# One-core embedding, attention and mixture-of-experts tower: attention sums taken before the value projection, residual and second bias folded into one product

**Trace summary.** How to read it: one execution, slowest core, us unless ns; L and a number is a source line. 1 busy time by engine, 2 the same in 40 slices (tenths; PEclk the granted TensorE clock), 3 DMA queues, 4 the chain that set the end, 5 groups by cost and what they waited for, 6 DMA issues and landing times.

```text
span 156.9 us, 2446 instructions
## 1 busy us (share of the span) xinstructions
PE 134.3 (86%) x795; PEld 76.2 (49%) x795; DVE 101.8 (65%) x378; ACT 62.0 (40%) x132; POOL 41.7 (27%) x53
## 2 busy tenths in 40 slices
PE   0998894799999999999979699999899898899720
PEld 0985562588767562473912366572345222322320
DVE  3987566647989889969654978957967114620342
ACT  2114353043533226656326065442762625651500
POOL 4877785001620002220000400001930700000370
PEclk9999999699999999999999999999999999999975
DMA  4577847950000156000046600026620046600011
GB/s 104 119 221 219 233 146 198 312 215 4 0 0 0 58 170 183 5 2 0 13 138 206 191 0 0 8 59 200 205 78 0 8 130 206 215 22 0 0 59 46
DMA packets 7904, 15.58 MB, mean 99 GB/s; under 512 B 1732, under 2 KB 2500, under 8 KB 7876
## 3 DMA queue, kind: packets, MB, share of 16 engines
q1 hardware_dynamic: 6416, 10.51, 21.5%
q0 software_dynamic: 1280, 4.72, 10.4%
q10 hardware_dynamic: 196, 0.21, 0.5%
HBM read 14.77 MB, written 0.66 MB: 98 GB/s over the span
## 4 chain that ended last, share of the span: by engine, by line
PE 43%; DMA 18%; issue 17%; POOL 12%; DVE 5%; ACT 2%; SPq 1%; DVEq 0%; POOLq 0%
PE bank L638 10%; PE bank L650 8%; DMA win<-gate_rows 8%; POOL win L264 8%; PE bank L567 5%; DMA win<-in_emb,window_at 5%; PE bank L600 5%; DMA gate_rows<-gates_t 3%; POOL ln_rstd L271 3%; PE bank L549 2%; PE bank L643 2%; DVE gated L1019 2%; PE bank L616 2%; DMA out<-y_out 1%; PE bank L657 1%
## 5 line engine op out<-in xcount | busy, mean ns | idle before, releaser
L416 ACT ACTIVATE hidden<-bank 128x512 f32<-128x512 f32 x64 | 34.3, 600 | 33.8 <-PE bank L638 29.1
L638 PE MATMUL bank<-gated,w_sb 64*128 64x512 f32 x128 | 34.8, 626 | 3.8 <-DVE gated L1019 2.7
L271 POOL TENSOR_TENSOR ln_rstd<-ln_var,minus_half 128x4 f32<-128x4 f32 x12 | 13.5, 1123 | 90.9 <-DVE ln_var L918 90.9
L1019 DVE TENSOR_TENSOR gated<-win,z_t 128x512 f32<-128x512 f32 x30 | 20.5, 700 | 15.0 <-DMA win<-gate_rows 14.9
L650 PE MATMUL bank<-hidden,ffn_raw 128*64 128x512 f32 x128 | 29.7, 600 | 0.0
L638 PEld LDWEIGHTS bank<-gated,w_sb 64*128 64x128 f32 x128 | 11.8, 185 | 17.8 <-DVE gated L1019 10.5
L264 POOL DMA_INDIRECT win<-in_emb,window_at x16 | 16.8, 1051 | 5.7 <-issue 4.5
L650 PEld LDWEIGHTS bank<-hidden,ffn_raw 128*64 128x64 f32 x128 | 8.3, 136 | 19.0 <-issue 13.0
L600 PEld LDWEIGHTS bank<-hv,probs 128*128 128x128 f32 x128 | 14.6, 192 | 1.4 <-issue 1.4
L600 PE MATMUL bank<-hv,probs 128*128 128x65 f32 x128 | 15.0, 275 | 0.2
L549 PE MATMUL bank<-ident,win 128*128 128x128 f32 x64 | 10.4, 289 | 4.7 <-DMA win<-in_emb,window_at 4.6
(11 more groups left out here) (121 smaller groups left out, 176.6 us busy)
## 6 DMA issues: line engine op xcount, KB each, us to landing
win<-gate_rows SPq DMA_DIRECT2D x60, 128.0 KB, 3.0
ffn_raw<-in_ffn_cols SPq DMA_DIRECT2D x1, 544.0 KB, 10.9
last_sb<-in_last_rows SPq DMA_DIRECT2D x2, 260.0 KB, 6.7
w_sb<-in_w SPq DMA_DIRECT2D x1, 512.0 KB, 9.9
out<-y_out SPq DMA_DIRECT2D x4, 128.0 KB, 2.0
win<-in_emb,window_at POOLq DMA_INDIRECT x16, 4.0
turned_raw<-in_turned_small ACTq DMA_DIRECT2D x1, 176.5 KB, 3.5
conv_w<-in_conv_chunks SPq DMA_DIRECT2D x1, 160.0 KB, 2.8
```

Of the source, the lines that this page charges most:

```text
L271: pool.tensor_tensor(t["rstd"][:, :], t["var"][:, :], minus_half[:, :], ALU.pow).then_inc(rstd_made[n], 1)
L416: act.activation(hidden[:, 2 * (n % HIDDEN_PAIRS) + a, :], up_banks[2 * (n % 2) + a][:, :], ACT.Relu).then_inc(hidden_made, 1)
L638: nc.tensor.matmul(up_banks[2 * (n % 2) + a][:, :], w1_sb[half, pair, :], gated[half, pair, :], start=True, stop=True).then_inc(up_ps, 1)
L1019: nc.vector.tensor_tensor(gated[:, pair, :], gate_rows_now, z2_t[b % 2][:, :], ALU.mult).then_inc(gated_made, 1)
```

**Old kernel.**

- median of 3 runs: 159.37 us (158.44 to 163.05)
- the profiled execution, its time: 158.73 us
- its span in the trace: 156.9 us, granted TensorE clock 0.971
- TensorE busy: 134.3 us, 86% of the span
- VectorE, ScalarE, GpSimd busy: 101.8 us, 62.0 us, 41.7 us
- TensorE's attention products (L600): 128 passes, 15.0 us
- first products into `down_bank` (L643, L644): 8 passes each, 4.3 us each, overlapping

**Task.**

```python
idx = clip(x[..., None] + arange(-4, 5), 0, VOCAB - 1)
h = einsum('btkh,ohk->bto', emb[idx], W) + b             # nine rows for each token
z = layernorm(h)
v = z @ attn_W                                            # graph attention
e = (v @ a1)[:, :, None] + (v @ a2)[:, None, :]
h = h + elu(softmax(where(e > 0, e, 0.01 * e)) @ v)
z = layernorm(h)
topk_vals, topk_idx = top_k(z @ gate_w + gate_b, 2)
hid = relu(einsum('bsh,ehf->bsef', z, w1) + b1)
expert_out = einsum('bsef,efh->bseh', hid, w2) + b2
moe = sum(softmax(topk_vals)[..., None] * take(expert_out, topk_idx), axis=2)
h = h + layernorm(z + moe) * gamma + beta
```

**Patch.** Attention: `zv` holds the normalised input z1 (63 columns, not projected) times the key factor, and that factor in column 63. It is the stationary operand, and `probs` moves, 512 columns at a time; the four key tiles accumulate in the two halves of `bank_b`, two in each. ScalarE copies that bank to `sums_t`, and four products with `att_w` (the matrix with its last row taken off the others, and a column that picks the denominator, both stacked twice so that the halves add) give what `att_ps` held before. The projection keeps one column in the place of 65.

Residual and second bias: GpSimd copies z2 into the columns 64 to 127 of `gates` ahead of their transposes, and one stationary block `first_w` (b2 in rows 0 to 15, the z2 rows in 64 to 127) makes both terms, 256 tokens into each half of `down_bank`, now in between the expert products.

Also, the gathers run in plain order, the late weight loads wait for a later gather, the rotation of `w1` is in two parts, and the pieces of all engines stand in another order.

```diff
-                act.activation(hv[b % 2][:, :, H:H + 1], f2_diff[b % 2][:, :].unsqueeze(2), ACT.Exp, scale=ALPHA).then_inc(exp_v_made, 1)
+                act.activation(zv[b % 2][:, :, ONE:H], f2_diff[b % 2][:, :].unsqueeze(2), ACT.Exp, scale=ALPHA).then_inc(exp_v_made, 1)
...
+            def copy_sums(b):
+                act.wait_ge(sums_ps, b + 1)
+                act.activation(sums_t[:, :], bank_b[:, :], ACT.Copy).then_inc(sums_made, 1)
...
-                    last = nc.tensor.matmul(small_nh(b)[:, q, :], z[0:H, q * PARTS:(q + 1) * PARTS], wh, start=True, stop=True)
-                last.then_inc(h_ps, 1)
+                    last = nc.tensor.matmul(f2_cols(b)[:, q:q + 1], z[0:H, q * PARTS:(q + 1) * PARTS], wf[0:H, 1, 0:1], start=True, stop=True)
+                last.then_inc(f2_cols_ps, 1)
...
-                    for i in range(TILES):
-                        last = nc.tensor.matmul(att_ps[:, i, :], probs[:, j, i * PARTS:(i + 1) * PARTS], hv[b % 2][:, j, :],
...
+                    a = j % 2
+                    last = nc.tensor.matmul(bank_b[a * H:(a + 1) * H, :], zv[b % 2][:, j, :], probs[:, j, :], start=(j < 2), stop=(j >= 2))
+                last.then_inc(sums_ps, 1)
+
+            def weigh_sums(b):
+                pe.wait_ge(sums_made, b + 1)
+                for q in range(TILES):
+                    last = nc.tensor.matmul(att_ps[:, q, :], sums_t[:, q * PARTS:(q + 1) * PARTS], att_w[:, :], start=True, stop=True)
+                last.then_inc(att_done, 1)
...
             def turn_gates(b):
                 pe.wait_ge(gates_made, b + 1)
+                pe.wait_ge(z2_kept, b + 1)
...
-            def begin_down(b):
-                if b > 0:
-                    pe.wait_ge(moe_made, b)
-                nc.tensor.matmul(down_bank[0:H, :], unfold[:, :], z2_t[b % 2][0:H, :], start=True, stop=False)
-                nc.tensor.matmul(down_bank[H:2 * H, :], b2_rows[H:2 * H, :], gates_t[b % 2][H:2 * H, :], start=True, stop=False)
+            def add_first_rows(b):
+                for a in range(2):
+                    now = slice(a * SEQ // 2, (a + 1) * SEQ // 2)
+                    nc.tensor.matmul(down_bank[a * H:(a + 1) * H, now], first_w, gates_t[b % 2][:, now], start=False, stop=False)
...
+            def keep_z2(b):
+                pool.wait_ge(z2_made, b + 1)
...
+                pool.tensor_copy(gates[:, :, H:2 * H], z2[b % 2][:, :, 0, :]).then_inc(z2_kept, 1)
...
-                nc.vector.tensor_tensor(hv[n][:, :, 0:H], small_nh(b)[:, :, 0:H], hv[n][:, :, H:NH].to_broadcast([PARTS, TILES, H]),
-                                        ALU.mult).then_inc(hv_made, 1)
+                nc.vector.tensor_tensor(zv[n][:, :, 0:ONE], z1[n][:, :, 0, 0:ONE], zv[n][:, :, ONE:H].to_broadcast([PARTS, TILES, ONE]),
+                                        ALU.mult).then_inc(zv_made, 1)
...
-            sp.wait_ge(gathered[2][TILES - 1], 16)
+            sp.wait_ge(gathered[3][1], 16)
...
             gather(1, 2)
+            gather(1, 3)
             gather(2, 0)
-            gather(1, 3)
             gather(2, 1)
+            gather(2, 2)
             gather(2, 3)
-            gather(3, 1)
             pool.wait_ge(const_made, 3)
             inverse_deviation(0, 0)
-            gather(2, 2)
             gather(3, 0)
+            gather(3, 1)
             gather(3, 2)
             gather(3, 3)
```

More of the change, by code:

```diff
@@ L26, in tower @@
     NH = H + 1
+    QUARTER = PARTS // 4
     ONE = H - 1
@@ L89, in tower @@
         exp_r = sb("exp_r", [PARTS, TILES])
-        hv = [sb(f"hv{n}", [PARTS, TILES, H + 1]) for n in range(2)]
+        zv = [sb(f"zv{n}", [PARTS, TILES, H]) for n in range(2)]
+        sums_t = sb("sums_t", [PARTS, SEQ])
         probs = sb("probs", [PARTS, TILES, SEQ])
@@ L163, in gates_loaded @@
             return b + (1 if pair >= SPREAD else 0)
-        ids_in, rows_in, edge_in, conv_in, turned_in, gate_wh_in, bc_in, w1_in, last_in, ffn_in = [
-            sem(n) for n in ("ids_in", "rows_in", "edge_in", "conv_in", "turned_in", "gate_wh_in", "bc_in", "w1_in",
+        ids_in, rows_in, edge_in, conv_in, turned_in, gate_w_in, bc_in, w1_in, last_in, ffn_in = [
+            sem(n) for n in ("ids_in", "rows_in", "edge_in", "conv_in", "turned_in", "gate_w_in", "bc_in", "w1_in",
                              "last_in", "ffn_in")]
@@ L182, in tower @@
         centred_made = [sem(f"centred_made{n}") for n in range(3)]
-        z1_made, z1_t_ps, z1_t_made, f2_ps, f1_ps, h_ps = [
-            sem(n) for n in ("z1_made", "z1_t_ps", "z1_t_made", "f2_ps", "f1_ps", "h_ps")]
+        z1_made, z1_t_ps, z1_t_made, f2_ps, f1_ps, f2_cols_ps = [
+            sem(n) for n in ("z1_made", "z1_t_ps", "z1_t_made", "f2_ps", "f1_ps", "f2_cols_ps")]
         f2_read, s_min_made, s_max_made, f2_diff_made, exp_a_made, exp_b_made, exp_r_made, exp_v_made = [
@@ L431, in _ @@
             copy_last_rows(1)
+            copy_score_weights()
             copy_windows(2, 0)
-            copy_score_weights()
             copy_z1(0)
+            copy_last_rows(2)
+            copy_windows(2, 2)
             exps(0)
+            copy_windows(2, 3)
             copy_convolution(1)
-            copy_windows(2, 2)
-            copy_last_rows(2)
-            copy_windows(2, 3)
             save_h0(1)
             copy_windows(3, 0)
+            copy_sums(0)
             exp_negative_part(0)
-            copy_convolution(2)
             copy_windows(3, 2)
             copy_windows(3, 3)
+            copy_last_rows(3)
+            copy_z1(1)
+            copy_convolution(2)
             save_h0(2)
-            copy_last_rows(3)
+            exps(1)
             copy_z2(0)
-            copy_z1(1)
             exp_gap(0)
+            copy_sums(1)
             copy_convolution(3)
@@ L453, in _ @@
             copy_gates(0)
-            exps(1)
+            exp_negative_part(1)
             hide(0, 0)
-            exp_negative_part(1)
+            copy_z1(2)
+            copy_z2(1)
             hide(0, 1)
             hide(0, 2)
-            copy_z1(2)
+            exp_gap(1)
             hide(0, 3)
-            copy_z2(1)
+            exps(2)
             hide(0, 4)
+            copy_gates(1)
+            copy_sums(2)
             hide(0, 5)
-            exp_gap(1)
             hide(0, 6)
-            exps(2)
-            copy_gates(1)
+            exp_negative_part(2)
             hide(0, 7)
-            exp_negative_part(2)
             empty_down(0)
@@ L472, in _ @@
             copy_z1(3)
+            copy_z2(2)
             hide(1, 1)
-            copy_z2(2)
             hide(1, 2)
+            exp_gap(2)
             hide(1, 3)
-            hide(1, 4)
-            exp_gap(2)
             exps(3)
             copy_gates(2)
+            copy_sums(3)
+            hide(1, 4)
             hide(1, 5)
+            exp_negative_part(3)
             hide(1, 6)
             hide(1, 7)
-            exp_negative_part(3)
             hide(2, 0)
+            copy_z2(3)
+            empty_down(1)
             hide(2, 1)
-            copy_z2(3)
             hide(2, 2)
-            empty_down(1)
+            hide(2, 3)
             exp_gap(3)
-            hide(2, 3)
             hide(2, 4)
+            copy_gates(3)
             hide(2, 5)
-            copy_gates(3)
             hide(2, 6)
             hide(2, 7)
+            empty_down(2)
             hide(3, 0)
             hide(3, 1)
-            empty_down(2)
             hide(3, 2)
@@ L591, in project, with attend @@
                 for q in range(TILES):
-                    last = nc.tensor.matmul(small_nh(b)[:, q, :], z[0:H, q * PARTS:(q + 1) * PARTS], wh, start=True, stop=True)
-                last.then_inc(h_ps, 1)
-            def attend(b, tiles_now=range(TILES)):
-                pe.wait_ge(hv_made, b + 1)
-                for j in tiles_now:
-                    pe.wait_ge(probs_made, b * TILES + j + 1)
-                    for i in range(TILES):
-                        last = nc.tensor.matmul(att_ps[:, i, :], probs[:, j, i * PARTS:(i + 1) * PARTS], hv[b % 2][:, j, :],
[L601 to L604, removed]
+                    last = nc.tensor.matmul(f2_cols(b)[:, q:q + 1], z[0:H, q * PARTS:(q + 1) * PARTS], wf[0:H, 1, 0:1], start=True, stop=True)
+                last.then_inc(f2_cols_ps, 1)
+            def attend(b):
+                pe.wait_ge(zv_made, b + 1)
+                for j in range(TILES):
+                    pe.wait_ge(probs_made, b * TILES + j + 1)
+                    a = j % 2
[6 more added lines that the diff above has]
+                last.then_inc(att_done, 1)
             def turn_z2(b):
@@ L627, in spread_gates @@
                 for a in range(SPREAD):
-                    half = slice(a * H, (a + 1) * H)
-                    nc.tensor.matmul(spread_banks[a][:, :], spread[half, a, :], gates_t[0][half, :], start=True, stop=True).then_inc(spread_ps, 1)
+                    rows = slice(a * QUARTER, (a + 1) * QUARTER)
```

(169 more changed lines are left out.)

158 lines of the change are left out of this document (80 added, 78 removed).

**After the run.** Change in run time: -6.9%.

The kernel after takes 147.95 us (median of 4, 147.03 to 148.82) against 158.92 us of the kernel before on the same chip (median of 4; 158.46 us without the one run of 163.05): a ratio of 0.931 with an interval from 0.925 to 0.937, 10.5 to 11 us less. Some executions take over 1.5% more than the fastest of their kernel, and the medians in the table of the experiments leave these out. The span of the profiled execution went from 156.9 to 146.4 us.

The account below looks back on a forecast made before the run. TensorE was taken as the limit from mid-span: 5.2 us of its passes plus 2.5 us from gathers minus 0.5 us for copies gives 7.2 us, from 159.4 to about 152 us, range 147.5 to 157.

Parts of the forecast that it names:

- TensorE as the limit: From mid-span TensorE is busy 19.77 of 20 us (60 to 80 us); passes taken off come off the end nearly whole.
- Attention, 2.7 us saved: Attention of one sequence on TensorE: 3.52 us becomes 2.85 us, saving about 0.7 us, or 2.7 us for four sequences.
- First products, 2.2 us saved: First products into the expert bank: 1.0 us becomes 0.46 us by four 256-column passes, 2.2 us saved in all.
- The shorter projection, 0.3 us: The projection on TensorE, made shorter, was put at 0.3 us saved.
- Gathers in plain order with the weights behind them, 2.5 us given back: In front, TensorE waited 4.6 us for gathers, 3.1 for one; plain order should give back about 2.5 us.
- the two copies: ScalarE's and GpSimd's copies lengthen the way from scores to gates; free where expert products fill the gap; 0.5 us taken off.
- The other side: Copies and hand-offs delay gates; TensorE stands 2 to 3 us in each of four sequences, about 163 us; slower: 0.06.

**Why the prediction was right, and where a step of it failed.**

The forecast was 152 us, with 147.5 to 157; 147.95 us was measured. The direction and the range held. The gain is half as large again as forecast (10.5 to 11 against 7.2 us). Nearly half of it has no term in the forecast's sum, and the time lies 0.45 us inside the range, so that the range held is in part luck.

**The main cause.** TensorE's stretch from the first expert product to the last fold, where TensorE is the limit and its granted clock is 1.00, became 8.15 us shorter (92.29 to 84.14 us), for two reasons of about the same size. Cheaper products: with both the old attention and the old first products put back in the new order, that stretch was 88.37 us, 4.2 us longer. The new order of the pieces: that same kernel, with the products of before, is still 3.9 us shorter in it than before although 1.0 us of first products moved into it, which makes 4.9 us for the order; TensorE's idle time in the stretch is 2.2 us in it and was 6.8 us before. Neither half alone gives the whole: the new products in the old order took 153.58 us and the old products in the new order 155.44 us, against 157.41 us of the kernel before in the same comparison. The latter came to its first expert product 3.7 us later than with the old attention put back alone, after 9.6 us at a granted clock of 0.65.

**TensorE as the limit, so that passes count, as long as the other engines keep up.** Right from the first expert product on: each set of passes put back in the new order cost about its own length there (1.7 us for two attentions, 2.7 us for four first products). It did not hold ahead of that, where two of the four attentions lie: there VectorE does not keep up with the shorter passes, as the next paragraph shows.

**Attention, 2.7 us saved.** The pieces were sized well where they do not wait, 1.72 + 1.04 us against the 2.85 us forecast. Put back alone, the old attention cost 1.8 us by the medians. The forecast counted four sequences, but the eight new passes need the four tiles of attention weights one after the other, and VectorE takes 0.7 to 0.8 us for each. For the two sequences ahead of the first expert product TensorE runs at that pace or waits for the copied sums: the new attention took 3.7 and 3.8 us there in all, the old one, put back, 3.6 us each. With the new products in the old order it gained nothing for the other two sequences either (2.9 + 1.04 us), because there TensorE comes to the passes while VectorE is still making the weights.

**First products, 2.2 us saved.** Right: put back alone they cost 2.0 us by the medians, and 2.7 us from the first expert product on. Four passes of 256 columns took 0.43 us. The Trainium skill, "TensorEngine Tiling (Array Packing)", Key Properties, says that different tiles can load and multiply in parallel. The trace agrees for the two old products, on different rows and columns of the array, which start 0.01 us apart, so that what was saved is one stretch of 1.0 us a sequence and not two (timeline of the kernel before; start us, us):

```profile
84.85 0.64 PE L643 MATMUL bank<-z_t,unfold 64*64 64x512 f32 x1
84.86 0.64 PE L644 MATMUL bank<-gates_t,ffn_raw 64*64 64x512 f32 x1
```

**The shorter projection, 0.3 us.** About right: its eight passes take 0.94 instead of 1.00 us, 0.24 us for four sequences.

**Gathers in plain order with the weights behind them, 2.5 us given back.** This step failed in the way it was thought. A wait of 3.1 us for one gather was taken as a price that comes off. In the old order with only that changed the kernel was slower, 159.90 and 161.23 us against 157.41: the weights came later, VectorE waited 4.5 us for them ahead of a copy of windows, and TensorE waited 3.2 us for that copy. In the new order, where the rotation of `w1` stands further back, the same lines are needed: put back as before, the kernel took 152.17 us at the best, 4.2 us more than with them, and in the traced run, of 154.63 us, the first expert product started 5.8 us later (60.46 instead of 54.64 us). The gathers are worth nothing or much, depending on what stands ahead of what.

**No term for the new order of the pieces.** This is the step that missed most of the difference. The forecast took off 0.5 us for the two copies, on ScalarE and GpSimd, and counted the reordering as nothing. The copies were indeed cheap (one wait of 0.7 us for the copied sums, none for the copy of z2, the normalised input of the experts). The order is worth 4.9 us from the first expert product on: 4.6 us of waits for gate rows and z2 that the timeline of the old order marks there are gone in the new, where three more pairs of expert products by `w1` of the running sequence stand behind the transposes of the next sequence's gates. The kernel before showed these waits one by one in TensorE's timeline; they were not priced.

**The other side**, 2 to 3 us of standing in each sequence for the copies and hand-offs, did not come: the largest wait for them is 0.7 us, once.

**What to carry to other kernels.**

Where engines follow a hand-made order, price the order as well as the work: for each trip of data out of the limiting engine and back (here 8 us from the gate transposes to the first gated tile) sum the work that stands behind its start in the program; what is missing is the wait. A wait seen in a trace is worth its length only if the piece behind it does not wait for something else that the cure makes later; changing the load order alone made the kernel 2 to 3% slower here, and with the new order of pieces around it at least 4.2 us hang on it. A shorter product gains only where its operands are ready: the new attention passes took 1.72 us behind an expert product and 2.9 us where they ran beside the engine that makes their weights. Test such parts both ways, added to the old kernel and taken from the new one.

**What the runs showed of the hardware that was not expected.**

A product with one moving column costs nearly as much as one with 65: eight passes of the projection took 0.94 us with one column and 1.00 us with 65. The load of the stationary operand fits that: the 32 loads of the projection (L615) are busy 4.2 us, 0.13 us each, where a pass takes 0.12 us. Groups of TensorE's weight loads in the kernel after (line, operation, shapes, count, busy us, mean ns, idle before):

```profile
L667 PEld LDWEIGHTS bank<-gated,w_sb 64*128 64x128 f32 x128 | 11.6, 185 | 14.5 <-issue 10.0 <-DVE gated L1064 4.0
L680 PEld LDWEIGHTS bank<-hidden,ffn_raw 128*64 128x64 f32 x128 | 8.3, 136 | 17.8 <-issue 11.1 <-ACT hidden L435 6.2
...
L572 PEld LDWEIGHTS bank<-ident,win 128*128 128x128 f32 x64 | 7.4, 146 | 5.9 <-DMA win<-in_emb,window_at 3.9 <-issue 1.9
...
L615 PEld LDWEIGHTS bank<-wf,z_t 64*128 64x128 f32 x32 | 4.2, 188 | 1.9 <-issue 1.9
...
L629 PEld LDWEIGHTS bank<-att_w,sums_t 128*128 128x128 f32 x32 | 3.9, 191 | 3.5 <-ACT sums_t L411 3.1 <-issue 0.3
```

The Trainium skill, "TensorE: Matmul & The Clock Gate", section LDWEIGHTS, says that the load goes by the columns of the stationary operand and not by its rows. For products the trace agrees: 64 and 128 rows of 128 columns took 185 and 191 ns in the mean, 128 rows of 64 columns 136 ns, which is less but not half. It is not the whole of it, since the loads of the transposes (L572), 128 by 128 as well, took 146 ns in the mean.

The clock also fell without a long wait ahead of it. With the old products in the new order TensorE went to half its clock in the midst of the attention of sequence 1: the passes start at 46.86 us, the granted clock was 1.00 up to 49.00 us and 0.50, the lower of its two levels (1.2 GHz), from 50.00 to 54.80 us, though no wait of more than 0.69 us stood in the 20 us ahead of 46.86 us. With the old attention alone put back, the same instructions at the same place (3.79 us instead of 4.94) kept full speed. Why the one fell and the other did not stays open.
